# Transposes of x and y placed inside the scores of an attention kernel

**Trace summary.** One profiled execution on the slowest core, in us unless ns is written; L12 is line 12 of the kernel. 1 busy time (PEld: TensorE's weight loads), 2 busy tenths in 40 slices (PEclk: granted clock), 3 DMA queues, 4 the chain that ended last, 5 costly groups with the idle time before them and its releaser, 6 DMA issues.

```text
span 545.8 us, 14404 instructions
## 1 busy us (share of the span) xinstructions
PE 523.1 (96%) x6014; PEld 295.8 (54%) x6014; DVE 399.7 (73%) x658; ACT 118.7 (22%) x248; POOL 25.5 (5%) x75
## 2 busy tenths in 40 slices
PE   8975899999999999999999999999999999999996
PEld 7443526546464646556464646456464736465444
DVE  1149768878878788978878787978878787887622
ACT  0130411305050312304050412204050402213030
POOL 1000000000000000000000000000000000000000
PEclk7896989999999999999999999999999999999999
DMA  8915647291937557391928466491919375580000
GB/s 297 410 36 227 254 186 312 97 407 31 376 127 309 194 220 291 121 390 27 419 82 327 168 248 264 148 364 54 424 51 366 129 284 230 187 310 17 20 18 17
DMA packets 21683, 115.15 MB, mean 211 GB/s; under 512 B 3231, under 2 KB 3231, under 8 KB 9119
## 3 DMA queue, kind: packets, MB, share of 16 engines
q1 hardware_dynamic: 21660, 114.81, 54.4%
HBM read 111.13 MB, written 3.67 MB: 210 GB/s over the span
## 4 chain that ended last, share of the span: by engine, by line
PE 93%; ACT 2%; DVE 2%; DMA 1%; issue 1%; SPq 0%; POOLq 0%; POOL 0%; ACTq 0%
PE scores L637 32%; PE attended L621 31%; PE bank_c L598 11%; PE bank_a L647 3%; PE bank_a L648 3%; PE bank_a L651 3%; PE scores L678 3%; PE scores L608 2%; ACT xnT L308 2%; PE bank_a L583 2%; PE bank_b L608 1%; PE attended L666 1%; PE bank_c L670 1%; DMA bkc<-in_L_xattn_bk 1%; DVE signs_low L517 0%
## 5 line engine op out<-in xcount | busy, mean ns | idle before, releaser
L372 DVE STREAM_TRANSPOSE turned<-keys 128x768 f32<-128x768 f32 x256 | 235.4, 954 | 41.7 <-PE scores L637 38.2
L637 PE MATMUL scores<-turned,qT 32*56 32x384 f32 (+1 forms) x4096 | 177.8, 486 | 7.8 <-DVE turned L372 7.8
L621 PE MATMUL attended<-keys,probsT 125*56 125x512 f32 x768 | 169.9, 599 | 2.4 <-ACT probsT L308 2.4
L637 PEld LDWEIGHTS scores<-turned,qT 32*56 32x56 f32 x4096 | 94.5, 126 | 93.0 <-issue 43.1
L621 PEld LDWEIGHTS attended<-keys,probsT 125*56 125x56 f32 x768 | 51.4, 131 | 108.6 <-issue 104.4
L308 ACT ACTIVATE xnT<-bank_a 128x480 f32<-128x480 f32 x16 | 9.1, 570 | 321.5 <-PE bank_a L583 321.5
L598 PE MATMUL bank_c<-xnT,wqk 128*128 128x112 f32 x512 | 61.2, 278 | 4.9 <-ACT xnT L308 4.9
L598 PEld LDWEIGHTS bank_c<-xnT,wqk 128*128 128x128 f32 x512 | 58.4, 192 | 8.5 <-ACT xnT L308 7.5
L308 ACT ACTIVATE qT<-qT 32x448 f32<-32x448 f32 x64 | 36.8, 576 | 21.3 <-DVE qT L405 20.1
L423 DVE TENSOR_REDUCE gmax<-scores 120x4 f32<-120x1536 f32 x16 | 28.1, 1757 | 17.2 <-PE scores L637 17.2
L324 ACT ACTIVATE probs<-scores,ebias 120x512 f32<-120x512 f32 x48 | 32.4, 683 | 13.2 <-DVE ebias L430 13.2
(11 more groups left out here) (76 smaller groups left out, 303.9 us busy)
## 6 DMA issues: line engine op xcount, KB each, us to landing
keys<-in_ctx SPq DMA_DIRECT2D x95, 1024.0 KB, 8.0
x_norm<-in_x SPq DMA_DIRECT2D x32, 112.0 KB
x_res<-in_x SPq DMA_DIRECT2D x32, 112.0 KB
out<-result SPq DMA_DIRECT2D x32, 112.0 KB
keys<-in_L_xattn_Wk SPq DMA_DIRECT2D x1, 1024.0 KB, 4.9
keys<-in_L_xattn_Wq SPq DMA_DIRECT2D x1, 1024.0 KB, 7.2
keys<-in_L_ffn_sign SPq DMA_DIRECT2D x1, 1024.0 KB, 22.4
keys<-in_ctx SPq DMA_DIRECT2D x1, 896.0 KB
```

The costliest lines, as they stand in the source:

```text
L372: nc.vector.transpose(turned[:, j % SLOTS, :, :, :].rearrange("p b k c -> p (b k) c"), keys[par][:, :, :, QUAD * j:QUAD * (j + 1)].rearran ...
L621: mm = pe.matmul(attended[b * HALF:b * HALF + T, :], probsT[0:Q, k, b * HALF:b * HALF + T], keys[par][0:Q, b, k, :], start=(k == 0), stop= ...
L637: mm = pe.matmul(columns[b * HALF:b * HALF + T, :, 0:n], qT[rows, (j - i) % QUADS, j // QUADS, b, :], turned[rows, j % SLOTS, b, :, 0:n], ...
```

**Old kernel.**

- median of three runs: 547.47 us (545.8 to 547.68)
- profiled execution, its own time: 547.56 us
- its span: 545.8 us
- TensorE busy: 523.1 us, 96% of the span
- VectorE busy: 399.7 us, 73%
- ScalarE busy: 118.7 us, 22%
- granted TensorE clock, after the first slices: full speed
- one step in the middle, scores to scores: 203.15 to 233.59 us: 30.44 us
- TensorE waiting for turned chunks in `score`, whole run: 7.8 us
- TensorE waiting for `xnT` in `queries`, whole run: 4.9 us
- the normalised y (`x1n`) in the step of the rows below: 241.33 to 241.84 us
- turned chunks fifteen and sixteen in that step: 241.75 to 243.58 us

**Reference program.**

```python
def xattn(text, features, Wq, bq, Wk, bk):
    Q = einsum('btx,dx->btd', text, Wq) + bq
    K = einsum('bpx,dx->bpd', features, Wk) + bk
    scores = einsum('btd,bpd->btp', Q, K) / sqrt(512)
    return einsum('btp,bpd->btd', softmax(scores), features)

x = x + xattn(layernorm(x), ctx, Wq, bq, Wk, bk)
x = x + einsum('bsi,io->bso', layernorm(x), sign) * softplus(scale)
```

**Modification.**

`score` takes the range of chunks that it is to do. The step calls it for chunks 0 to 13, then issues the two sets of transposes, then calls it for chunks 14 and 15. The queries follow behind that as before.

```diff
-            def score(p):
-                pe.wait_ge(q_spread_act, p * QUADS + QUADS)
-                pe.wait_ge(q_spread_dve, p * 6 + 6)
-                if not is_first(p):
-                    pe.wait_ge(exp_ready, p * GROUPS)
-                for j in range(J):
+
+            LATE = 2
+
+            def score(p, js):
+                if js[0] == 0:
+                    pe.wait_ge(q_spread_act, p * QUADS + QUADS)
+                    pe.wait_ge(q_spread_dve, p * 6 + 6)
+                    if not is_first(p):
+                        pe.wait_ge(exp_ready, p * GROUPS)
+                for j in js:
                     pe.wait_ge(turned_ready, p * J + j + 1)
...
             def step(p, par, half):
                 first, last = is_first(p), is_last(p)
-                score(p)
+                score(p, range(0, J - LATE))
                 if not last:
                     transpose_x(p + 1)
                 if not first:
                     transpose_y(p - 1)
+                score(p, range(J - LATE, J))
                 if not last:
                     queries(p + 1)
```

**Forecast.** The prediction took TensorE, busy 96% of the span, to bound the kernel. 15 steps at 0.46 us (6.9 us) and about 1 us for the last gave 547.5 - 7.9 = 539.6 us, 8 in 10 between 535 and 544.5.

**After the run.** The kernel now needs 1.5% less time.

| | before | after |
|---|---|---|
| median of four runs each | 547.55 us (545.80 to 547.68) | 538.68 us (537.86 to 539.46) |
| ratio, 95% interval | | 0.9845 (0.9821 to 0.9870) |
| span of the profiled execution | 545.8 us | 536.9 us |
| TensorE busy | 523.1 us | 518.3 us |
| a middle step, scores to scores | 30.44 us | 29.92 us |

What follows compares the result with a forecast made beforehand.

Steps and rivals of the forecast that it cites:

- The size per step: End of a step's scores: transposes at 242.78, queries start at 245.28 instead of 245.74, 0.46 us less per step.
- The allowance of 0.1 us: Between the eight transposes (0.94 us) and the fifteenth chunk: 0.1 us, an own estimate, for going back to small products.
- The way to a slower kernel: Full drain and refill around the transposes, 0.6 us more on both sides: step about 0.7 us longer, 558 us; slower 0.05.
- What the change doesn't get: Ahead of the fifteenth chunk: transposes can't fill all the wait for turned chunks, as the 32-row products drain first, 0.59 us.
- The softmax chain: Starts about 0.8 us later; about 2.9 us of slack before the probabilities' transposes become 1.6, still off the path.
- The last step: Its feed-forward no longer waits for a copy, which gives about 1 us.
- The sum: 6.9 us over 15 steps plus about 1 us from the last step: 547.5 - 7.9 = 539.6 us.

**Why the prediction was right, and where a term was wrong.**

The prediction was 539.6 us (535 to 544.5) from 547.5 us, with 0.86 for faster; measured were 538.68 against 547.55 us.

**The main cause.** The change takes ScalarE's copy of the transposed x (of the next step; y is that of the step before) out of TensorE's path. Before, the queries waited for it behind the transposes, 4.9 us in the whole run by the profile; after, 0.8 us. Of the 0.52 us that a middle step lost, about 0.32 are this copy, and 0.21 a wait for the sixteenth turned chunk, which came to be there in time. With x's transposes moved ahead of the scores, so that nothing stands inside them and all waits for turned chunks remain, the kernel took 539.90 us, and a middle step 30.10 instead of 30.44 us: the copy alone is 0.34 us per step (that kernel's time also holds 1.7 us of a higher granted clock in its first step). With only x's transposes inside the scores it took 536.40 us, with only y's 551.25 us, against 547.25 us of the kernel before. So the gain hangs on x, the one whose copy TensorE waits for, and not on filling a gap with transposes.

**The size per step: right.** I had put the transposes 9.2 us behind the scores' start, since they can't begin before the small products have drained; two chunks and the queries followed from there, 0.46 us less per step. The trace after has the transposes at 9.20 us and the queries 0.52 us earlier than before, 11.63 instead of 12.15 us. There are two terms. From the start of the transposes to the start of what follows them it is 0.97 us instead of 1.29, which is the copy, 0.32 us. From the start of the fifteenth chunk to what follows the sixteenth it is 1.46 us instead of 1.67, which is the wait for the sixteenth turned chunk, 0.21 us. The allowance of 0.1 us for going back to the small products was too large: the eight transposes with that change took 0.97 us, not 1.04. The way to a slower kernel that I had named, 0.6 us more on both sides of the transposes and 558 us in all, did not come: 0.60 us of idle loads stand ahead of them, as I had counted, and 0.15 us behind.

**What the change doesn't get: right.** The 0.60 us of waiting for VectorE ahead of the fifteenth chunk isn't filled. The transposes have 120 rows and came 0.60 us behind the 32-row products; the idle time kept its length and changed its name. With VectorE's normalising of y moved behind its last two turned chunks instead, which removes most of these waits at their source (idle loads of 0.16 and 0.35 us ahead of the two last chunks in place of 0.60 and 0.64), a step fell by 0.37 us and the kernel from 547.25 to 541.01 us. Whether the two changes add up was not run; without the wait, the 0.60 us ahead of the transposes would stand inside the scores with nothing beside it. The Trainium skill, in its page TensorEngine Tiling (Array Packing), under Key Properties, says that a change of the tiling mode makes TensorE drain. The traces agree in this direction: 0.59 or 0.60 us of idle loads stand between the 32-row products and the transposes in the middle steps of all six profiles. On the way back the loads are idle for only 0.15 us. That the change of mode, and not another property of these products, makes the 0.60 us was not tested.

**The softmax chain: right in the middle steps.** I had said that the chain from the row maximum over the exponentials to the transposes of the probabilities would start 0.8 us later and stay off the path. It did, and 1.6 us of the 2.9 us of slack are left: the last exponential ended at 214.59, the transposes that need it were loaded at 216.22. In the first step, where no feed-forward stands between, it did come onto the path: the queries started 1.00 us earlier behind the scores' start, the attended sum 0.82 us.

**The last step: wrong.** The term of about 1 us that the last step was to give, as its feed-forward no longer waits for a copy, had the wrong sign. The copy's wait of 0.66 us did go, but this step has no queries, and the feed-forward then ran into the second part of y, which VectorE makes behind the row maximum and so behind the end of the scores: 1.03 us of waiting, and the step from the scores' start to the attended sum took 17.01 instead of 16.57 us. The loss is the 0.44 us by which the scores end later with y's transposes inside them. With y's transposes left behind the scores and x's inside, the last step with the end took 38.23 us, as long as before. I had read the slack of the softmax chain in a middle step and not asked what it was where the queries, which made that slack, are missing.

**The sum.** I had counted 15 steps at 0.46 us, 6.9 us, and 1 us for the last. The profiles show 0.82 us for the first step, 7.21 for the next 13, and 0.28 us lost in the last but one, where a weight load came late: 7.75 us together; the last step and the end lost 0.42 us. That is 7.3 us. The other 1.6 us between the two profiles lie in the setup, whose code is the same and whose time varied from 44.9 to 47.2 us over six profiles. By the medians the gain is 8.9 us and by the ratio 8.5, with an interval from 7.1 to 9.8 us, which holds both sums. That the forecast of 7.9 us came so near is in part luck: the last step came out 1.4 us worse than I had it, the other steps 0.85 us better, and the 1.6 us of the setup made up the rest.

**What to carry to other kernels.**

When one engine's result goes through a copy on another and comes back, look for the first use behind the copy, and issue the producer one piece of other work earlier; only the piece whose copy is waited for is worth moving. A gap in a stream of small tiled products isn't free room for a full-array operation: that operation waits for the stream to end, which here took as long as the gap (0.60 us), and a gap made by a late producer is better removed on the producer's side. Redo the sum of slack for the first and the last step of a pipeline, where parts that fill the time elsewhere are missing.

**What the runs showed of the hardware.**

Transposes that use 120 rows behind a stream of 32-row products started their first load 0.59 or 0.60 us after the last small load, in the middle steps of every kernel; going the other way, from transposes to small products, the loads were idle only 0.15 us, and from four transposes to the queries, both with all rows, not at all. A set of four transposes alone between two chunks took 0.56 us (239.21 to 239.77), two sets together 0.97 us.

The granted clock in the attended sum of the first step was not the same in all kernels: 0.72 in the kernel before in the stretch from 69 to 75 us, 0.69 after the change from 66.5 to 72 us, 1.00 with x's transposes ahead of the scores, from 69 to 74 us. In each, TensorE had waited for the copy of the probabilities just before, for 2.39, 1.86 and 1.85 us. With only x's transposes inside the scores the wait was 1.85 us too, and the clock 0.69 from 68.5 to 74 us. Equal waits thus gave different clocks; what decided it is left open.
